# A transformer block with ternary weights: the first stage before the up projection, in another order

**Trace summary.** The page is one execution under the profiler, slowest core; times in us unless marked ns, Lnnn a source line. Parts: engine busy times, 40 slices in busy tenths (PEclk is TensorE's granted clock), DMA queues, the critical chain, the costliest instruction groups (busy, mean ns, idle before and its releaser), DMA issues.

```text
span 1669.8 us, 17032 instructions; the slowest of 8 cores (1658.0 to 1669.8 us)
## 1 busy us (share of the span) xinstructions
PE 1428.6 (86%) x6509; PEld 666.7 (40%) x6632; DVE 971.4 (58%) x738; ACT 458.7 (27%) x489; POOL 63.3 (4%) x48
## 2 busy tenths in 40 slices
PE   1654320199999999999999999999999999999996
PEld 0233210044444444444444444444444444444443
DVE  0267563365555555555676777777755665755666
ACT  0055544355545544444333333200000000000003
POOL 1033230000000000000000000000000000000000
PEclk9975555599999999999999999999999999999998
DMA  9439999946899998888999999744455454444544
GB/s 291 161 109 305 320 305 330 342 177 227 288 343 340 336 335 307 306 304 313 337 335 330 338 339 344 269 151 152 151 202 201 152 202 151 153 152 153 202 173 202
DMA packets 61669, 422.64 MB, mean 253 GB/s; under 512 B 9540, under 2 KB 9684, under 8 KB 11732
## 3 DMA queue, kind: packets, MB, share of 16 engines
q1 hardware_dynamic: 37440, 276.84, 47.7%
q10 hardware_dynamic: 19380, 136.01, 24.3%
q0 software_dynamic: 4768, 8.69, 1.5%
HBM read 405.03 MB, written 16.78 MB: 253 GB/s over the span
## 4 chain that ended last, share of the span: by engine, by line
PE 81%; DMA 9%; DVE 5%; issue 3%; POOL 1%; SPq 1%; ACT 1%; ACTq 0%; DVEq 0%; POOLq 0%
PE ps L363 53%; PE ps L372 25%; DMA slot<-w_up 7%; DMA wcm_s<-w_c_model 2%; POOL slot L239 1%; PE ps_f L264 1%; SPq L201 1%; DVE acc_v L514 1%; DVE bnst L533 1%; PE ps_u L307 1%; PE ps_f L260 0%; PE ps_f L281 0%; DVE slot L529 0%; DVE ost L650 0%; DVE sb L549 0%
## 5 line engine op out<-in xcount | busy, mean ns | idle before, releaser
L363 PE MATMUL ps<-s_fm,tern 128*128 128x512 bf16 x4014 | 881.7, 379 | 6.6 <-DVE tern L586 2.4
L363 PEld LDWEIGHTS ps<-s_fm,tern 128*128 128x128 bf16 x4096 | 401.1, 98 | 486.1 <-issue 4.6
L583 DVE TENSOR_SCALAR tern<-stq,hc 128x2048 bf16<-128x2048 f32 x172 | 221.3, 1286 | 436.2 <-PE ps L363 150.3
L586 DVE SCALAR_TENSOR_TENSOR tern<-stq,hc,tern 128x2048 bf16<-128x2048 f32 x172 | 404.5, 2352 | 19.0 <-DVE tern L583 1.4
L372 PE MATMUL ps<-tern,hid 128*128 128x512 bf16 x1881 | 412.5, 379 | 2.1
L460 ACT ACTIVATE sts<-sts 128x2048 f32<-128x2048 f32 x128 | 244.3, 1909 | 270.4 <-DMA sts<-w_down 188.6
L372 PEld LDWEIGHTS ps<-tern,hid 128*128 128x128 bf16 x1920 | 187.8, 98 | 226.8 <-issue 0.5
L483 ACT ACT_TABLE_LOAD x1 | 1.3, 1283 | 566.1 <-DVE sqv L642 566.1
L475 ACT ACTIVATE hid<-ps,hc 128x1024 bf16<-128x1024 f32 x64 | 71.2, 1113 | 135.9 <-PE ps L363 125.1
L624 DVE SCALAR_TENSOR_TENSOR hid<-ps,hc,hid 128x1024 bf16<-128x1024 f32 x64 | 81.8, 1278 | 0.2 <-DVE hc L567 0.2
L307 PE MATMUL ps_u<-ident_s,slot 128*128 128x128 f32 x128 | 29.8, 410 | 53.3 <-ACT ufm L437 51.6
(11 more groups left out here) (82 smaller groups left out, 402.4 us busy)
## 6 DMA issues: line engine op xcount, KB each, us to landing
slot<-w_up SPq DMA_DIRECT2D x64, 1024.0 KB, 21.4
sts<-w_gate ACTq DMA_DIRECT2D x64, 1024.0 KB, 7.9
sts<-w_down ACTq DMA_DIRECT2D x64, 1024.0 KB, 8.8
stq<-w_gate SPq DMA_DIRECT2D x64, 1024.0 KB, 8.5
stq<-w_down SPq DMA_DIRECT2D x64, 1024.0 KB, 4.8
stq<-w_up SPq DMA_DIRECT2D x48, 1024.0 KB, 9.2
slot<-u SPq DMA_DIRECT2D x8, 1024.0 KB, 22.0
s_scr<-slot POOLq DMA_DIRECT2D x32, 256.0 KB, 9.2
```

The source lines that it names most:

```text
L363: mm = e.matmul(pp[:, 512 * h:512 * (h + 1)], tern[n % 3][:, 128 * c:128 * (c + 1)], s_fm[:, T * c + 512 * h:T * c + 512 * (h + 1)], start ...
L583: e.tensor_scalar(out=dst[:, lo:hi], in0=src[:, lo:hi], scalar1=col(m, 1), scalar2=None, op0=ALU.is_lt).then_inc(v_qa, 1)
L586: e.scalar_tensor_tensor(out=dst[:, lo:hi], in0=src[:, lo:hi], scalar=col(m, 0), in1=dst[:, lo:hi], op0=ALU.is_gt, op1=ALU.subtract).then_ ...
```

**Old kernel.**

| | before |
|---|---|
| median of 3 runs | 1672.13 us (1670.0 to 1672.36) |
| profiled execution | 1671.38 us |
| its span, slowest core (core 2) | 1669.8 us |
| spans of all cores | 1658.0 to 1669.8 us |
| PE, DVE, ACT, POOL busy | 86%, 58%, 27%, 4% of the span |
| DMA | 422.64 MB, 253 GB/s in the mean |

**Reference program.**

```python
# layer 0: x is (2, 4096, 2048), f32
state = u @ W_b_rank @ W_b_state              # 2048 -> 64 -> 256
state = apply_butterfly(state, A_factors)     # 8 levels of 2x2: a 256x256 matrix, a Kronecker product
y = state @ W_c_rank @ W_c_model + D_vec * u  # 256 -> 64 -> 2048
x = layernorm(u + y)
def ternary_quant(w):
    scale = mean(abs(w)) + 1e-8
    return clip(round(w / scale), -1, 1) * scale
hidden = silu(x @ ternary_quant(W_up).T) * (x @ ternary_quant(W_gate).T)   # 2048 -> 8192
out = layernorm(x + hidden @ ternary_quant(W_down).T)
```

**Modification.** The sums of w_up start with the first chunk, ahead of and between the token tiles, on other engines' turns; a tile of u is loaded for every four chunks of w_up; the last chunk comes in quarters. The small operands go ahead of u on one queue. The fold builds two 16x16 Kronecker products with four VectorE operations, spreads them with three selecting matmuls, and goes on with fewer matmuls and no transposes. The residual stores wait for the threshold and then for one matmul chunk of up each. 8 chunks of w_up stay in SBUF in place of 16, so 56 in place of 48 are loaded again in up. The sums of w_gate and w_down get another rhythm.

```diff
-RES = 16
+RES = 8
     def on_vector(i):
-        return i % 3 == 0
+        return i % 3 == 2 and i > 2
+    vec = [i for i in range(EC - 2) if on_vector(i)]
+    sca = [i for i in range(EC - 2) if not on_vector(i)]
+    upto = (6, 10, 14, 19, 24, 30, 36, 42)
         @block.sync
-            for t in range(TT):
+            e.dma_start(out=ax_s[:], in_=ax_in).then_inc(d_fold[0], 16)
+            e.dma_start(out=sel_s[:], in_=sel_in).then_inc(d_fold[1], 16)
...
+            e.dma_start(out=wcm_s[:], in_=wcm_in).then_inc(d_fold[4], 16)
+            def load_u(t):
                 e.dma_start(out=slot[8 + t][:], in_=u_in[128 * t:128 * (t + 1), :]).then_inc(d_u[t], 16)
+            load_u(0)
+            load_u(1)
             for i in range(EC):
-                s = sum_slot(i)
-                if 8 <= i < 56:
+                if i % 4 == 0 and 0 < i <= 24:
+                    load_u(i // 4 + 1)
+                if i >= 8:
                     sum_waits(e, i - 8)
-                elif i >= 56:
-                    e.wait_ge(d_st[i - 56], 64)
-                    e.wait_ge(v_sb, i - 55)
-                e.dma_start(out=slot[s][:], in_=wu_in[sum_chunk(i)]).then_inc(d_w[s], 16)
+                if i < EC - 1:
+                    e.dma_start(out=slot[i % 8][:], in_=wu_in[sum_chunk(i)]).then_inc(d_w[i % 8], 16)
+            for q in range(4):
+                e.dma_start(out=slot[7][:, 512 * q:512 * (q + 1)],
+                            in_=wu_in[7][:, 512 * q:512 * (q + 1)]).then_inc(d_l[q], 16)
         @block.gpsimd
-                if t:
-                    e.wait_ge(v_s, t)
-                    for n in range(4):
-                        e.dma_start(out=s_scr[n, :, t - 1, :],
-                                    in_=slot[7 + t][:, 512 * n:512 * (n + 1)]).then_inc(d_st[t - 1], 16)
...
+            e.wait_ge(v_h, 3)
+            for t in range(TT):
+                e.wait_ge(v_s, t + 1)
                 if t:
+                    e.wait_ge(*mm_done(t - 1))
+                for n in range(4):
+                    e.dma_start(out=s_scr[n, :, t, :],
+                                in_=slot[8 + t][:, 512 * n:512 * (n + 1)]).then_inc(d_st[t], 16)
         @block.tensor
+            e.wait_ge(v_fold, 4)
+            e.matmul(ps_f2[:, 0:256], sel_s[:, 256:384], lo_s[:], start=True, stop=True).then_inc(t_fold, 1)
+            for ch in range(2):
+                e.matmul(ps_f[:, 256 * ch:256 * (ch + 1)], sel_s[:, 128 * ch:128 * (ch + 1)], hi_s[:],
+                         start=True, stop=True).then_inc(t_fold, 1)
...
         @block.scalar
+            w_sum(0)
+            w_sum(1)
+            done = 2
             for t in range(TT):
...
-                upto = 27 * (t + 1) // 8
-                for i in mine[done:upto]:
-                    w_sum(i)
-                done = upto
+                for i in range(done, upto[t]):
+                    if not on_vector(i):
+                        w_sum(i)
+                done = upto[t]
...
-            e.wait_ge(t_sT, 2 * TT)
+            e.wait_ge(p_z, TT)
+            e.wait_ge(t_r, TT)
             load_sum(0)
             load_sum(1)
...
+                    if n >= 32 and n % 4 == 0:
+                        e.wait_ge(d_st[n // 4 - 8], 64)
                     e.activation(out=hid[:, T * n:T * (n + 1)], in_=ps[n % 4][:], func=AF.Silu,
                                  scale=col(0, 2)).then_inc(a_silu, 1)
-                for _ in range(2 if n < 24 and n % 2 else 1):
+                for _ in range(2 if (n < 8 and n % 2) or n % 8 == 0 else 1):
         @block.vector
-            for lvl in range(8):
...
+            e.tensor_tensor(out=a01, in0=ax[:, :, 0, :], in1=ax[:, :, 1, :], op=ALU.mult).then_inc(v_fold, 1)
+            e.tensor_tensor(out=a23, in0=ax[:, :, 2, :], in1=ax[:, :, 3, :], op=ALU.mult).then_inc(v_fold, 1)
...
+            e.wait_ge(v_st, len(vec) + 1)
+            e.wait_ge(a_wst, len(sca) + 1)
+            e.tensor_reduce(out=accr[:, 0:1], in_=acc_u[:, 0:64], axis=AXX, op=ALU.add).then_inc(v_red, 1)
+            for q in (1, 3):
+                e.wait_ge(d_l[q], 16)
+                e.tensor_reduce(out=acc_u[:, 64 + q:65 + q], in_=slot[7][:, 512 * q:512 * (q + 1)], axis=AXX,
+                                op=ALU.add, apply_absolute_value=True).then_inc(v_st, 1)
...
-                    for q in range(4):
-                        quant(0, 512 * q, 512 * (q + 1))
+                    quant(0, 0, 256)
+                    quant(0, 256, 512)
+                    quant(0, 512, 1024)
+                    quant(0, 1024, 2048)
```

More of the change, by code:

```diff
@@ L19 @@
 CH = 2048
-RES = 16
+RES = 8
 EPS = 1e-5
-NST = 22
 def build_core():
@@ L29, in build_core @@
     wb_in = nc.dram_tensor("w_b_rank", [D, 64], F32, kind="ExternalInput").ap()
-    at_in = nc.dram_tensor("a_t", [8, 2, 2], F32, kind="ExternalInput").ap()
-    pt_in = nc.dram_tensor("pt_all", [8, 2, 256], F32, kind="ExternalInput").ap()
+    ax_in = nc.dram_tensor("a_x", [16, 128], F32, kind="ExternalInput").ap()
+    sel_in = nc.dram_tensor("sel", [16, 384], F32, kind="ExternalInput").ap()
     wbsT_in = nc.dram_tensor("w_bs_t", [256, 64], F32, kind="ExternalInput").ap()
@@ L52, in build_core @@
     d_u = [sem(f"d_u{t}") for t in range(TT)]
-    d_w = [sem(f"d_w{s}") for s in range(16)]
+    d_w = [sem(f"d_w{s}") for s in range(8)]
+    d_l = [sem(f"d_l{q}") for q in range(4)]
     d_q = [sem(f"d_q{i}") for i in range(2)]
@@ L77, in build_core @@
     hc = EN(nc.sbuf_tensor("hc", [128, 12], F32))
-    acc_v = EN(nc.sbuf_tensor("acc_v", [128, NST + 1], F32))
-    acc_a = EN(nc.sbuf_tensor("acc_a", [128, 44], F32))
+    acc_u = EN(nc.sbuf_tensor("acc_u", [128, 68], F32))
     acc_s = EN(nc.sbuf_tensor("acc_s", [128, 2 * EC], F32))
@@ L114, in build_core @@
     with ExitStack() as s:
-        at_s = s.enter_context(nc.sbuf_tensor("at_s", [2, 16], F32))
-        pt_s = s.enter_context(nc.sbuf_tensor("pt_s", [2, 8 * 256], F32))
-        t1_s = s.enter_context(nc.sbuf_tensor("t1_s", [2, 256], F32))
+        ax_s = s.enter_context(nc.sbuf_tensor("ax_s", [16, 128], F32))
+        sel_s = s.enter_context(nc.sbuf_tensor("sel_s", [16, 384], F32))
+        a01_s = s.enter_context(nc.sbuf_tensor("a01_s", [16, 32], F32))
+        a23_s = s.enter_context(nc.sbuf_tensor("a23_s", [16, 32], F32))
+        hi_s = s.enter_context(nc.sbuf_tensor("hi_s", [16, 256], F32))
+        lo_s = s.enter_context(nc.sbuf_tensor("lo_s", [16, 256], F32))
+        lox_s = s.enter_context(nc.sbuf_tensor("lox_s", [128, 256], F32))
         m_s = s.enter_context(nc.sbuf_tensor("m_s", [128, 512], F32))
@@ L121, in build_core @@
         wcm_s = s.enter_context(nc.sbuf_tensor("wcm_s", [64, D], F32))
-        g1_s = s.enter_context(nc.sbuf_tensor("g1_s", [64, 256], F32))
-        g1t_s = s.enter_context(nc.sbuf_tensor("g1t_s", [128, 128], F32))
+        h_s = s.enter_context(nc.sbuf_tensor("h_s", [128, 128], F32))
         g2t_s = s.enter_context(nc.sbuf_tensor("g2t_s", [64, 64], F32))
@@ L133, in build_core @@
         ps_f = s.enter_context(nc.psum_tensor("ps_f", [128, 512], F32))
-        ps_f2 = s.enter_context(nc.psum_tensor("ps_f2", [64, 512], F32))
+        ps_f2 = s.enter_context(nc.psum_tensor("ps_f2", [128, 512], F32))
         ps_u = [s.enter_context(nc.psum_tensor(f"ps_u{i}", [128, 512], F32)) for i in range(2)]
@@ L170, in sum_chunk @@
         return i + RES if i < EC - RES else i - (EC - RES)
[L172 to L176, removed]
     def on_vector(i):
-        return i % 3 == 0
+        return i % 3 == 2 and i > 2
+    vec = [i for i in range(EC - 2) if on_vector(i)]
+    sca = [i for i in range(EC - 2) if not on_vector(i)]
+    upto = (6, 10, 14, 19, 24, 30, 36, 42)
     def sum_waits(e, i):
         if on_vector(i):
-            e.wait_ge(v_st, i // 3 + 1)
+            e.wait_ge(v_st, vec.index(i) + 1)
         else:
-            e.wait_ge(a_wst, i - i // 3)
+            e.wait_ge(a_wst, sca.index(i) + 1)
     with nc.Block() as block:
@@ L191, in _ @@
         def _(e):
-            for t in range(TT):
+            e.dma_start(out=ax_s[:], in_=ax_in).then_inc(d_fold[0], 16)
+            e.dma_start(out=sel_s[:], in_=sel_in).then_inc(d_fold[1], 16)
+            e.dma_start(out=wcr_s[:].rearrange("p (k m) -> p k m", m=64),
+                        in_=wcr_in.rearrange("(k p) m -> p k m", p=128)).then_inc(d_fold[2], 16)
+            e.dma_start(out=wbsT_s[:].rearrange("p (k m) -> p k m", m=64),
+                        in_=wbsT_in.rearrange("(k p) m -> p k m", p=128)).then_inc(d_fold[3], 16)
+            e.dma_start(out=wcm_s[:], in_=wcm_in).then_inc(d_fold[4], 16)
+            def load_u(t):
                 e.dma_start(out=slot[8 + t][:], in_=u_in[128 * t:128 * (t + 1), :]).then_inc(d_u[t], 16)
+            load_u(0)
+            load_u(1)
             for i in range(EC):
-                s = sum_slot(i)
-                if 8 <= i < 56:
+                if i % 4 == 0 and 0 < i <= 24:
+                    load_u(i // 4 + 1)
+                if i >= 8:
```

(183 more changed lines are left out.)

**Predicted.** Transfers were taken to bound the first stage: 231 us of loads plus 8 and 5 us start up near 244 us, 84 us earlier; less 6 us lost in up, 78 us saved gives 1594 us, range 1578 to 1620.

**Outcome.** Run time went down by 2.9%.

The changed kernel takes 1622.66 us (median of 4 runs, 1620.51 to 1624.92) beside 1671.41 us (4 runs); the ratio is 0.9712 (0.9700 to 0.9724). It is 2.9% faster, and 29 us above the forecast.

A forecast was written before the change was run, and what follows sets the result against it.

The forecast's parts named there:

- 335 GB/s: First stage: DMA rate assumed for the 77.5 MB that must land before up, taking 231 us.
- shortens the fold's chain, so that the slots turn over from the start: First stage: with earlier sums and stores moved out, up begins near 244 us, 84 us earlier.
- 19 us of queueing: Up's first eight chunks: some six chunks too many are wanted from the queues, costing 19 us of queueing.
- PSUM's four buffers hide most of it; I charge 6 us: Up's first eight chunks: buffers hide most of the 19 us of queueing, leaving a 6 us loss.
- the 5 us from last sum to first matmul: End of the first stage: 5 us added between w_up's last sum and up's first matmul.
- The 8 us for the slow start: Start of the first stage: 8 us added because transfers begin slower, at 290 GB/s.
- The rival of slow transfers: DMA only 290 GB/s throughout: first stage saves 52 us, up and gate take 926 us, total 1705 us; slower: chance 0.03.
- 77.5 MB: First stage: what must still land, 67.1 MB of w_up, 8.4 MB of u, about 2 MB of small operands.

**Why the prediction was wrong.**

The main cause of the gain is the one forecast: transfers bound the first stage, and the change keeps the queues busier and gives them less to bring. Up starts 61.5 us earlier in the median of the cores (324.3 to 262.8 us), and up gives 12.4 us back (the rest, from up's first matmul to the end, grows from 1341.9 to 1354.3 us); 49 us is what the kernel gained. Three parts share the 61.5 us, shown by putting them back:

- With stores and fold both as before, up started at 299.2 us: 25 us come from the order of loads and sums and what is left of the change. This remainder was not split further.
- The new fold is worth 13 us with the stores in the first stage (299.2 to 286.1) and 16 us without them (278.6 to 262.8).
- The stores moved out are worth 21 us with the old fold (299.2 to 278.6) and 23 us with the new (286.1 to 262.8). 8.4 MB at 335 GB/s is 25 us.

The parts are known to some 5 us: in two kernels with the same first stage, run on different chips, up started at 248.2 and 243.7 us.

The forecast was 1594 us, 78 us saved, and two steps of it failed.

The larger: "shortens the fold's chain, so that the slots turn over from the start", by which up was to begin 84 us earlier. The shorter fold uncovered another wait, to which the forecast gave no time. The fold's matmuls ended at 26 us, and tile 0 stood until 58 us for two casting loads on the GpSimd queue, w_b_rank and a bf16 identity, issued at 1.6 and 3.0 us, which the old fold had covered. The sums stand behind the tiles' steps in the engines' programs, so the 8 slots stayed full and the DMA share was 0.78 and 0.80 in the two stretches from 40 to 120 us. With w_b_rank on the sync queue ahead of u and cast by VectorE, tile 0 started at 23 to 26 us, the share was 0.99 to 1.00, and up started at 248.2 us: 15 us of the 23 us that were missing. Of the other 8, some 4 come of counting from 328.29 us, the latest of the cores before, where the median is 324.3; the last 4 lie within the difference between chips. The changed kernel's own cores say the same: the one whose casting loads came 12 us sooner (tile 0 at 45.9 us) started up at 251.0 us.

The other: up's first chunks were to ask for more than the queues bring, 19 us of queueing, and "PSUM's four buffers hide most of it; I charge 6 us". That term was 12 to 14 us. The buffers absorb lag only if the activation that frees them runs, and on ScalarE it comes behind sums that wait for loads. It takes both loads to stall: with the stores in the first stage the rest took 1342.0 us, and with the doubled sums of up's first chunks (two sums of ScalarE beside one chunk of matmuls) moved later, stores unmoved, 1343.9 us. So the reload of 8 more chunks, which is in both, costs 2 us at most. Up also took back part of what the first stage gained: with w_b_rank moved alone, the rest took 1358.9 us, and the ratio fell only to 0.9663.

With w_b_rank moved and the doubled sums later, the ratio is 0.9517 (0.9498 to 0.9536), 1592 us on a chip with 1672 us before, which is about the forecast. So the two steps account for nearly all of the error, but the agreement to 2 us is in part luck: up started 80.6 us earlier in place of 84, and the rest grew by 0.9 us in place of 6. Of the other terms, 335 GB/s was right (337 to 341 GB/s from 40 to 200 us there), and so were the 5 us from last sum to first matmul (4.7 in the changed kernel). The 8 us for the slow start are more than the 5.4 us that 40 us at 290 GB/s come to; the 271 GB/s that this kernel had in its first 40 us come to 7.6.

The rival of slow transfers, 290 GB/s throughout, did not occur: the windows of the changed kernel show 330 GB/s from 300 to 950 us. Its price was wrong too. It sets 926 us of transfers against 841 us of matmuls, where the row of up's and gate's matmuls has 881.7, and 77.5 MB at 290 GB/s with the 5 us put up's start at 272 us, 56 us earlier and not 52. The sum is then about 1660 us, not slower than before.

**What to carry to other kernels.**

When a long step is shortened, list every wait that the next stage has besides it, with its time of landing: one that was covered becomes the new start, and here it ate 15 us. The trace of the kernel before already had the landing, 63.5 us after its issue. Small operands that gate the first tile went best ahead of the large loads here, on the queue that delivered them in 9.2 us. Time saved by moving transfers into a later stage can be lost there, 12 us here, if an engine's program has work that frees buffers behind work that waits for loads, and the stage asks for more loads than the queues bring; asking for fewer was enough to keep it.

**What the hardware showed that was not expected.**

The same 2048x64 matrix landed 53.4 us after its issue on the GpSimd queue, with a cast to bf16, and 9.2 us after it on the sync queue, as f32 and ahead of u. By the fit that the Trainium skill gives for loads from GpSimd ("DMA: Bandwidth & Descriptors", section "Anatomy of one DMA — SWDGE (gpsimd) path", 2.0 us plus bytes over 436 GB/s), 256 KB would take an estimated 2.6 us; beside saturated queues the trace shows twenty times that, and the trace decides.

Until 58 us the GpSimd queue had moved 2,208 packets with 0.30 MB, the sync queue 2,671 with 15.14 MB: nearly packet for packet, at 136 bytes against 5.7 KB each. In the kernel before it is closer still, on core 2: 438 packets on each of the two from 40 to 50 us, and from 20 to 30 us, with ScalarE's queue at work as well, 223 on the sync queue, 225 on ScalarE's and 222 on GpSimd's.

The same page of the Trainium skill (section "Queues, rings and completion order") states that each DMA engine takes turns between its queues by packets; these counts agree. What the profile counts as a packet was here about one row (2,208 for the 2,176 rows of the two casting loads), so the counts do not tell how many rows go in one turn. On the core whose casting loads came 12 us sooner, 1,209 of the 2,208 packets went in the first 10 us, against 443 on core 6. Which of queue, cast and place in the order makes the difference between 53.4 and 9.2 us was not tried apart.
